# Three units of batch 1's first layer moved ahead of batch 0's second layer, high-part products first, and some layer heads in halves

## The chip, the cores and the metric

One core of one Trainium2 chip runs the kernel. The metric is the device time of one execution in microseconds (us); lower is better. A change of less than about 0.2% can't be told from none here. The engines are TensorE (PE; PEld is its weight load), VectorE (DVE), ScalarE (ACT), GpSimd (POOL) and SyncE (SP), each with its own instruction stream that runs in order, tied together by semaphores.

## What is computed

Four audio signals of 120000 samples go through six strided 1-D convolutions of 128 channels, each followed by a group norm over 32 groups of channels and the whole length, and by GELU. Then come a projection to 192, a linear-attention block and a feed-forward block, each with a residual.

```python
CONV_LAYERS = [(128, 10, 5), (128, 3, 2), (128, 3, 2), (128, 3, 2), (128, 3, 2), (128, 2, 2)]
def _block(x, cw, cb, gw, gb, stride):
    y = lax.conv_general_dilated(x, cw, (stride,), 'VALID', ...) + cb[None, :, None]
    yg = y.reshape(B, NUM_GROUPS, C // NUM_GROUPS * T)
    mu, var = yg.mean(axis=-1, keepdims=True), yg.var(axis=-1, keepdims=True)
    yn = ((yg - mu) * lax.rsqrt(var + EPS)).reshape(B, C, T)
    return jax.nn.gelu(yn * gw[None, :, None] + gb[None, :, None])
...
h = tok(x)                       # six blocks, then a projection to 192
h = h + attn(layernorm(h))       # linear attention, 12 heads
h = h + ffn(layernorm(h))
```

The norm is what orders the work: no output of a layer can go through GELU before the whole layer of that batch has been convolved and its statistics are known.

## The kernel before

Layer 0 needs no wait for a norm in the loop: its statistics are worked out ahead of time. Layers 1 to 5 are cut into **units** of eight rows of 125 positions (1000 input columns, 500 output columns); a layer 1 of one batch has 24 units, layer 2 has 12, layer 3 six, layer 4 three, layer 5 two. Layers 1 to 4 end with a small "final" slot of 125 columns. Units and finals of all batches stand in one list of 204 **slots**, written out by `plan()`; L2b0j3 below means layer 2, batch 0, unit 3. `number()` then gives each unit the slot in which its earlier stages are issued. The first unit of a layer and batch is its **head**: it waits for the coefficients of the layer before.

One unit goes through these stages:

- ACT: GELU from the layer before (`gelu`, L421) into `geluf`, which has two buffers (NG = 2), so a GELU waits for the low part of the unit two before it (`lo_done`). For layer 1 the input comes from `p_l`, layer 0's product, which PE makes in `first` (L731).
- POOL: a cast to float16, the **high part** (`high`, L349), into a ring `ringA`, `ringB` or `ringL`. For the second unit of a layer POOL first copies the head's edge rows (`wrap`, L345), which waits for the head's low part.
- DVE: GELU minus high part, the **low part** (`low`, L591).
- PE: the convolution (`conv`, L763): for each of three taps three products, high weight by high input, high weight by low input, low weight by high input. That is nine matmuls of 500 columns (six in layer 5), in tap order, all behind a wait on `lo_done`.
- ACT: eviction of the result from PSUM to `y` (L443), which for layers with a reader in flight waits until the batch before has been read. DVE: statistics of it (`bn_stats`, L634).

At the end of a layer DVE forms the moments (L598 to L601), PE sums groups of channels (`group`, L769, in PE's stream behind the conv of slot `group_at`), DVE and POOL form the coefficients (L606 to L617, L333). The weights and the set-up of the later transformer blocks are worked on between the slots of the last batches. While a layer 1 is being convolved, PE also turns the next batch's input (L673) and ACT keeps it (L431).

Ahead of the change, batch 1's first layer (stream A) and batch 0's second layer (stream B) alternate one by one right behind batch 0's first layer:

```python
for i in range(5):
    slots.extend([l2[2 * i], a[2 * i], l2[2 * i + 1], a[2 * i + 1]])
```

## Time and profile before

| what | value |
|---|---|
| median of 3 runs | 944.23 us (944.14 to 944.88) |
| profiled execution, its own time | 943.55 us |
| span of its trace | 941.8 us, so 1.75 us lie outside it |
| PE busy | 806.5 us, 86% of the span |
| DVE, ACT, POOL busy | 647.8 us (69%), 490.6 us (52%), 387.7 us (41%) |
| convolutions and their stages | from about 57 us to 593 us of the span |
| granted TensorE clock, mean | 0.942 of full speed |

Full speed is 2.4 GHz, and the other level of the clock is half of it. Busy shares are means over stages with different limits, so the rows below go by stage and by place.

### The profile page before, as it was taken

What the parts mean: (1) busy time and instruction counts of PE and PEld (TensorE: products, weight loads), DVE (VectorE), ACT (ScalarE), POOL (GpSimd) and SP (SyncE); (2) the same over time, 40 slices, a digit from 0 to 9 for tenths busy, and PEclk for the clock granted to TensorE, in tenths of its full rate; (3) what the DMA queues carried; (4) which work ended last, traced back from release to release, by engine and by line L of the source; (5) the groups of instructions that cost most, each with busy time, mean ns of one, the idle gap of its engine ahead of it and who ended that gap; (6) DMA issues with size and microseconds to landing.
All of it is one profiled execution on the core that took longest, in us unless ns stands there. A gap on an engine that the chain in (4) does not pass through costs nothing.

```text
span 941.8 us, 14280 instructions
## 1 busy us (share of the span) xinstructions
PE 806.5 (86%) x5212; PEld 527.3 (56%) x5212; DVE 647.8 (69%) x1291; ACT 490.6 (52%) x775; POOL 387.7 (41%) x367
## 2 busy tenths in 40 slices
PE   5788959999889998898997845779898999989996
PEld 5644525545445453444443322659797888877874
DVE  4859748888788887888778784677675835444442
ACT  0766748777577775776555542244343443233322
POOL 1046427765567655786345432155252330000000
PEclk9579979999999999999999986899997999999999
DMA  5000000000000000000000000100000000000000
GB/s 124 0 1 1 2 0 1 1 1 1 1 1 1 1 5 20 1 1 1 1 1 12 26 1 0 32 1 2 1 1 1 1 6 1 14 24 13 14 13 24
DMA packets 9410, 8.33 MB, mean 9 GB/s; under 512 B 4979, under 2 KB 7587, under 8 KB 9343
## 3 DMA queue, kind: packets, MB, share of 16 engines
q1 hardware_dynamic: 5887, 6.51, 2.5%
q10 hardware_dynamic: 3456, 0.93, 0.7%
q8 instruction: 42, 0.69, 0.3%
q14 instruction: 25, 0.20, 0.1%
HBM read 5.04 MB, written 2.30 MB: 8 GB/s over the span
## 4 chain that ended last, share of the span: by engine, by line
PE 59%; DVE 17%; issue 9%; POOL 7%; ACT 6%; DMA 1%; ACTq 0%; POOLq 0%; DVEq 0%
PE p_y L763 25%; PE bank L1703 14%; PE bank L1721 5%; PE p_l L731 3%; ACT geluf L421 3%; DVE ringA L591 3%; PE bank L1809 3%; PE bank L1745 2%; POOL ringA L349 2%; POOL ringB L349 2%; DVE ringB L591 1%; DMA y<-in_L_tok_cw 1%; DVE bstA L634 1%; PE bank L1747 1%; POOL gs L333 1%
## 5 line engine op out<-in xcount | busy, mean ns | idle before, releaser
L763 PE MATMUL p_y<-ringA,wT 128*128 128x500 f16 (+1 forms) x1095 | 255.0, 379 | 19.9 <-DVE ringA L591 19.8
L349 POOL CAST ringA<-geluf 128x1000 f16<-128x1000 f32 x117 | 160.5, 1373 | 99.3 <-ACT geluf L421 60.1
L763 PEld LDWEIGHTS p_y<-ringA,wT 128*128 128x128 f16 x1095 | 101.5, 98 | 132.3 <-DVE ringA L591 26.7
L443 ACT COPY y<-p_y 128x500 f32<-128x500 f32 (+1 forms) x204 | 110.7, 543 | 108.2 <-PE p_y L763 107.4
L591 DVE TENSOR_TENSOR ringA<-geluf,ringA 128x1000 f16<-128x1000 f32 x117 | 150.8, 1290 | 18.7 <-POOL ringA L349 17.8
L763 PE MATMUL p_y<-ringB,wT 128*128 128x500 f16 (+1 forms) x621 | 141.0, 372 | 20.0 <-DVE ringB L591 19.1
L421 ACT ACTIVATE geluf<-y,coef 128x1000 f32<-128x1000 f32 (+1 forms) x92 | 110.3, 1203 | 60.3 <-DVE ringA L591 23.7
L421 ACT ACTIVATE geluf<-p_l,coef 128x1000 f32<-128x1000 f32 x96 | 113.8, 1187 | 26.3 <-DVE ringA L591 20.4
L634 DVE BATCH_NORM_STATS2 bstA<-y 128x6 f32<-128x500 f32 (+2 forms) x124 | 80.4, 649 | 52.8 <-ACT y L443 51.3
L349 POOL CAST ringB<-geluf 128x1000 f16<-128x1000 f32 x63 | 88.1, 1398 | 65.0 <-ACT geluf L421 52.8
L763 PEld LDWEIGHTS p_y<-ringB,wT 128*128 128x128 f16 x621 | 57.7, 99 | 87.0 <-DVE ringB L591 25.1
L1135 POOL TENSOR_SCALAR q<-q 88x375 f32<-88x375 f32 x48 | 55.7, 1161 | 86.8 <-ACT q L1195 86.4
L591 DVE TENSOR_TENSOR ringB<-geluf,ringB 128x1000 f16<-128x1000 f32 x63 | 78.3, 1244 | 11.1 <-POOL ringB L349 10.7
L1721 PE MATMUL bank<-front,y 128*125 128x264 f16 (+2 forms) x432 | 70.0, 292 | 0.5 <-DVE shared L1551 0.5
L731 PE MATMUL p_l<-x0T,w0T 100*128 100x250 f16 x384 | 59.0, 278 | 13.2 <-ACT geluf L421 12.5
L1145 POOL TENSOR_TENSOR small<-small,mhalf 125x3 f32<-125x3 f32 x8 | 6.8, 854 | 137.4 <-DVE small L1481 137.4
L731 PEld LDWEIGHTS p_l<-x0T,w0T 100*128 100x128 f16 x384 | 37.1, 100 | 39.0 <-issue 17.5
L1721 PEld LDWEIGHTS bank<-front,y 128*125 128x125 f16 x432 | 54.8, 144 | 5.2 <-DVE shared L1551 1.2
L634 DVE BATCH_NORM_STATS2 bstB<-y 128x6 f32<-128x500 f32 (+2 forms) x72 | 43.9, 609 | 19.2 <-ACT y L443 18.9
L1195 ACT ACTIVATE q<-bank,small 88x375 f32<-88x375 f32 x48 | 27.3, 569 | 48.8 <-PE bank L1703 48.8
L1703 PE MATMUL bank<-w1T,shared 128*125 128x192 f32 x288 | 48.6, 328 | 1.5 <-ACT shared L1213 1.5
L1703 PEld LDWEIGHTS bank<-w1T,shared 128*125 128x125 f32 x288 | 46.7, 188 | 2.3 <-ACT shared L1213 2.3
(332 smaller groups left out, 1214.4 us busy)
## 6 DMA issues: line engine op xcount, KB each, us to landing
y<-in_x SPq DMA_DIRECT2D x2, 844.4 KB
out<-fcn SPq DMA_DIRECT2D x4, 281.2 KB
out<-fcn SPq DMA_DIRECT2D x3, 279.0 KB
y<-in_L_tok_cw ACTq DMA_DIRECT2D x4, 192.0 KB, 7.6
fcn<-in_L_ffn_w_fc SPq DMA_DIRECT2D x1, 576.0 KB, 3.9
front<-in_L_ffn_w_proj SPq DMA_DIRECT2D x1, 384.0 KB, 3.2
front<-in_L_attn_W_qkv SPq DMA_DIRECT2D x1, 288.0 KB, 2.7
front<-in_L_ffn_w_proj SPq DMA_DIRECT2D x1, 192.0 KB, 3.7
```

The costliest lines, as they stand in the source:

```text
L349: pool.tensor_copy(ring_rows(u, 0, 2, first_row(u)), split_ap(geluf, u)).then_inc(hi_done, 1)
L421: nc.scalar.activation(dst, src, GELU, bias=cf[:, 1:2], scale=cf[:, 0:1]).then_inc(gelu_done, 1)
L443: nc.scalar.copy(y_out(t), p_y[:, t.bank, 0:t.size]).then_inc(evac_done, 1)
L591: nc.vector.tensor_tensor(ring_rows(u, 1, 2, first_row(u)), split_ap(geluf, u), ring_rows(u, 0, 2, first_row(u)), ALU.subtract).then_inc(l ...
L634: stats = nc.vector.bn_stats(bst[t.stream][:, t.j * 6:t.j * 6 + 6], y[t.layer][:, t.j * OC + skip:t.j * OC + size])
L731: last = pe.matmul(p_l0[:, 2 * par + i // 2, (i % 2) * 2 * P:(i % 2 + 1) * 2 * P], w0T16[:, i, :], buf(x0T, TK, [[1, 2 * P]], off=u.j * 2 ...
L763: last = pe.matmul(o, lhs, rhs, start=(m == 0), stop=(m == len(ops) - 1))
L1135: pool.tensor_scalar(t, t, FEPS, None, ALU.add).then_inc(q_eps.sem, 1)
L1195: S.activation(q1T(b, g, half * HALF, HALF), bank[0:2 * M, QX, 0:HALF], ACT.Exp, scale=unscale[0:2 * M, 0:1]).then_inc(q_exp.sem, 1)
L1703: last = pe.matmul(out, lhs, rhs, start=(n == 0), stop=(n == len(pairs) - 1))
L1721: last = pe.matmul(bank[0:P, b0 + k, 0:nk], lhs, rhs[:, c0 + k * nk:c0 + (k + 1) * nk], start=first, stop=final)
L1809: last = pe.matmul(bank[0:P, MIXED[r % 2], g * 2 * VW:(g + 1) * 2 * VW], q1T(b, g, r * P, P), kvm[:, b % 2, g, :], start=True, stop=True)
```

## The change

Four edits.

1. In `plan()`, batch 1's units j0 to j2 of layer 1 (`ASIDE = 3`) stand ahead of batch 0's layer 2, and the other units of both are dealt out so that the list is the same as before from slot 43 on.
2. Their outputs can't go to `y[1]`, which still holds batch 0's layer 1, so they go to `y[4]`, unused then; a POOL copy of 1500 columns brings them back a few slots later (`brought_back`).
3. In every unit's convolution all products of the high input come first (six of nine, four of six in layer 5), behind a wait on `hi_done`; the products of the low input come last, behind a wait on `lo_done`.
4. Eight heads (layer 5 of every batch, layers 2 to 4 of batch 3, layer 2 of batch 0) go through GELU, cast and low part in two halves of 500 columns.

```diff
+        if b == 1:
+            slots.extend(a[0:ASIDE] + l2[0:2] + a[3:4] + l2[2:4] + a[4:5] + l2[4:5] + a[5:6] + l2[5:7] + a[6:7] + l2[7:8] + a[7:8])
+            slots.extend(l2[8:9] + a[8:9] + l2[9:10] + a[9:10])
-        for i in range(5):
+        for i in range(5 if b > 1 else 0):
...
+        u.halved = u.head and u.layer >= 2 and (u.batch == B - 1 or u.layer == 5 or u.layer == 2 and u.batch == 0)
...
+        u.aside = u.layer == 1 and u.batch == 1 and u.j < ASIDE and not u.final
+        u.read = 0 if u.aside else max(readers, default=0)
...
+        to = y[4] if u.aside else y[u.layer]
+        return to[:, u.j * OC:u.j * OC + u.size]
...
+            if u.halved:
+                pool.wait_ge(gelu_half, u.half)
+                if u.free:
+                    pool.wait_ge(conv_done, u.free)
+                pool.tensor_copy(half_rows(u, 0, 0), half_gelu(u, 0)).then_inc(hi_half, 1)
+                pool.wait_ge(gelu_done, u.g + 1)
+                pool.tensor_copy(half_rows(u, 0, 1), half_gelu(u, 1)).then_inc(hi_done, 1)
...
+            if t.c == back["at"] + 1:
+                pool.wait_ge(evac_done, back["written"])
+                pool.wait_ge(gelu_done, back["after"])
+                pool.tensor_copy(y[1][:, 0:ASIDE * OC], y[4][:, 0:ASIDE * OC]).then_inc(brought_back, 1)
...
+            if u.halved:
+                nc.scalar.activation(half_gelu(u, 0), src[:, 0:4 * P], GELU, bias=cf[:, 1:2], scale=cf[:, 0:1]).then_inc(gelu_half, 1)
+                nc.scalar.activation(half_gelu(u, 1), src[:, 4 * P:8 * P], GELU, bias=cf[:, 1:2], scale=cf[:, 0:1]).then_inc(gelu_done, 1)
...
+            if u.halved:
+                v.wait_ge(hi_half, u.half)
+                v.tensor_tensor(half_rows(u, 1, 0), half_gelu(u, 0), half_rows(u, 0, 0), ALU.subtract)
+                v.wait_ge(hi_done, u.g + 1)
+                v.tensor_tensor(half_rows(u, 1, 1), half_gelu(u, 1), half_rows(u, 0, 1), ALU.subtract).then_inc(lo_done, 1)
...
-                pe.wait_ge(lo_done, t.g + 1)
+                pe.wait_ge(hi_done, t.g + 1)
...
-                       for k in range(TAPS[n]) for wp, xp in ((0, 0), (0, 1), (1, 0))]
+                       for xp, wps in ((0, (0, 1)), (1, (0,))) for k in range(TAPS[n]) for wp in wps]
             for m, (o, lhs, rhs) in enumerate(ops):
+                if not t.final and m == 2 * TAPS[n]:
+                    pe.wait_ge(lo_done, t.g + 1)
```

On PE, at the end of batch 0's layer 1 (the final's last three matmuls read `wrapA`; `p_m` is the group sum; `ringA` with `wT1` is layer 1, `ringB` with `wT2` layer 2), there stood before:

```order
L763 MATMUL p_y<-wrapA,wT1 128x124 x3
L769 MATMUL p_m<-gs,quad 128x2 [waits gn_stat]
L763 MATMUL p_y<-ringB,wT2 128x500 [waits evac_done,lo_done]
L763 MATMUL p_y<-ringB,wT2 128x500 x8
L731 MATMUL p_l0<-x0T,w0T16 128x250 [waits gelu_done,t_kept]
L731 MATMUL p_l0<-x0T,w0T16 128x250 x3
```

and now, at the same place:

```order
L815 MATMUL p_y<-wrapA,wT1 128x124 x3
L723 MATMUL p_t<-ident16,front 100x125 [waits rest_split,t_kept]
L723 MATMUL p_t<-ident16,front 100x125
L815 MATMUL p_y<-ringA,wT1 128x500 [waits evac_done,hi_done]
L815 MATMUL p_y<-ringA,wT1 128x500 x5
L815 MATMUL p_y<-ringA,wT1 128x500 [waits lo_done]
L815 MATMUL p_y<-ringA,wT1 128x500 x2
L821 MATMUL p_m<-gs,quad 128x2 [waits gn_stat]
```

The group sum stands one unit later. Two more units of layer 1 follow it, and then the head of layer 2. Each convolution has its wait on the low part two thirds of the way through.

On ACT, at the same place, there stood before (L443 is an eviction, L421 a GELU, L431 the kept input):

```order
L443 COPY y1<-p_y 128x125 [waits conv_done]
L421 ACTIVATE geluf<-p_l0,coef0 128x1000 [waits lo_done,l0_done]
L421 ACTIVATE geluf<-y1,coef 128x1000 [waits lo_done,gn_coef]
L443 COPY y2<-p_y 128x500 [waits conv_done]
L421 ACTIVATE geluf<-y1,coef 128x1000 [waits lo_done] x2
```

and now (L487 is the eviction, L460, L461 and L463 are GELUs):

```order
L487 COPY y1<-p_y 128x125 [waits conv_done]
L473 CAST x0T<-p_t 100x250 [waits t_mm]
L487 COPY y4<-p_y 128x500 [waits conv_done]
L473 CAST x0T<-p_t 100x250 [waits t_mm]
L487 COPY y4<-p_y 128x500 [waits conv_done]
L460 ACTIVATE geluf<-y1,coef 128x500 [waits lo_done,gn_coef]
L461 ACTIVATE geluf<-y1,coef 128x500
L463 ACTIVATE geluf<-y1,coef 128x1000 [waits lo_done]
L463 ACTIVATE geluf<-p_l0,coef0 128x1000 [waits lo_done,l0_done]
L473 CAST x0T<-p_t 100x250 [waits t_mm]
L487 COPY y4<-p_y 128x500 [waits conv_done]
```

The head's GELU, now in two, stands behind the evictions of the first two units that were moved, and the eviction of the third stands behind three GELUs.

On POOL, at the last layer 5 of the program (batch 3; L349 is the cast, L333 the power of the norm), there stood before:

```order
L333 TENSOR_TENSOR gs<-gs,mhalf 128x1 [waits gn_var] x2
L349 CAST ringL<-geluf 128x1000 [waits conv_done,gelu_done]
L349 CAST ringL<-geluf 128x500 [waits conv_done,gelu_done]
L333 TENSOR_TENSOR gs<-gs,mhalf 128x1 [waits gn_var]
L1064 TENSOR_TENSOR y1<-y1 125x1152
```

and now:

```order
L357 TENSOR_TENSOR gs<-gs,mhalf 128x1 [waits gn_var] x2
L374 CAST ringL<-geluf 128x500 [waits conv_done,gelu_half]
L376 CAST ringL<-geluf 128x500 [waits gelu_done]
L381 CAST ringL<-geluf 128x500 [waits gelu_done,conv_done]
L357 TENSOR_TENSOR gs<-gs,mhalf 128x1 [waits gn_var]
```

The head's cast is two casts of half the columns, the first of which waits for the first half of the GELU alone.

## Rows read from the trace of the kernel before

**Rows 1.** Stages: window, length, busy us (instructions) of PE, PEld, DVE, ACT, POOL, PEclk, DMA.

```profile
497.00:513.00 16.00, 11.00 (x43) 4.15 (x44) 15.05 (x32) 10.63 (x15) 8.55 (x9) 1.00 0.06 17
553.00:594.00 41.00, 20.79 (x89) 9.97 (x88) 21.70 (x59) 11.52 (x18) 8.09 (x10) 0.66 0.00 0
...
122.40:136.10 13.70, 6.61 (x21) 3.15 (x22) 5.26 (x14) 3.27 (x4) 3.29 (x6) 0.50 0.00 1
```

**Rows 2.** Waits of PE, whole span: who waited for whom, us, times, longest.

```profile
PE p_y L763 <- DVE ringA L591: 19.8, 10, 6.8
PE p_y L763 <- DVE ringB L591: 19.1, 12, 5.7
```

**Rows 3.** Waits of ACT from 284 to 300 us.

```profile
ACT geluf L421 <- DVE ringB L591: 2.0, 4, 0.8
...
ACT y L443 <- PE p_y L763: 0.5, 1, 0.5
```

**Rows 4.** Chain that ended last: start, us, what.

```profile
103.94 1.93 PE p_y L763 x9
106.41 1.93 PE p_y L763 x9
...
142.54 3.86 PE p_y L763 x18
```

**Rows 5.** Timeline at the end of batch 0's layer 1: start, us, instruction, [idle before].

```profile
119.84 0.50 PE L763 MATMUL p_y<-ringA,wT 128*128 128x125 f16 x6
...
126.49 1.22 ACT L421 ACTIVATE geluf<-y,coef 128x1000 f32<-128x1000 f32 x1 [4.59 <-DVE coef L617]
...
127.77 1.02 POOL L349 CAST ringB<-geluf 128x1000 f16<-128x1000 f32 x1 [1.76 <-ACT geluf L421]
...
130.08 3.93 PE L763 MATMUL p_y<-ringB,wT 128*128 128x500 f16 x9 [5.69 <-DVE ringB L591]
...
134.85 2.69 PE L763 MATMUL p_y<-ringA,wT 128*128 128x500 f16 x9
...
139.90 2.10 PE L763 MATMUL p_y<-ringB,wT 128*128 128x500 f16 x9 [2.35 <-DVE ringB L591]
```

**Rows 6.** Timeline at the head of batch 1's layer 2.

```profile
243.16 1.02 POOL L349 CAST ringB<-geluf 128x1000 f16<-128x1000 f32 x1 [1.92 <-ACT geluf L421]
...
246.51 2.10 PE L763 MATMUL p_y<-ringB,wT 128*128 128x500 f16 x9 [2.28 <-DVE ringB L591]
```

**Rows 7.** Timeline at 148 us: a low part and a cast that overlap.

```profile
147.82 1.20 DVE L591 TENSOR_TENSOR ringA<-geluf,ringA 128x1000 f16<-128x1000 f32 x1
...
148.22 1.68 POOL L349 CAST ringB<-geluf 128x1000 f16<-128x1000 f32 x1 [0.43 <-ACT geluf L421]
```

**Rows 8.** Lines by form: ACT's and POOL's halves, and POOL's float32 work.

```profile
L421 ACT ACTIVATE geluf<-y,coef 128x500 f32<-128x500 f32 x4 | 3.2, 804 | 1.3 <-DVE ringA L591 1.2
...
L349 POOL CAST ringL<-geluf 128x500 f16<-128x500 f32 x4 | 2.4, 602 | 5.4 <-ACT geluf L421 5.3
...
L1064 POOL TENSOR_TENSOR y<-y 125x1152 f32<-125x1152 f32 x4 | 8.9, 2226 | 0.0
```

**Rows 9.** Timeline of the last two layers of batch 3.

```profile
560.03 1.02 POOL L349 CAST ringA<-geluf 128x1000 f16<-128x1000 f32 x1 [1.77 <-ACT geluf L421]
...
564.11 3.93 PE L763 MATMUL p_y<-ringA,wT 128*128 128x500 f16 x9 [6.78 <-DVE ringA L591]
...
569.15 2.29 DVE L591 TENSOR_TENSOR ringA<-geluf,ringA 128x1000 f16<-128x1000 f32 x2
...
570.39 3.93 PE L763 MATMUL p_y<-ringA,wT 128*128 128x500 f16 x9 [2.35 <-DVE ringA L591]
...
574.41 3.38 PE L763 MATMUL p_y<-ringA,wT 128*128 128x500 f16 x15
...
584.94 1.20 DVE L591 TENSOR_TENSOR ringL<-geluf,ringL 128x1000 f16<-128x1000 f32 x1 [2.37 <-POOL ringL L349]
...
586.20 2.68 PE L763 MATMUL p_y<-ringL,wT 128*128 128x500 f16 x6 [5.33 <-DVE ringL L591]
```

More of the change, by code:

```diff
@@ L33 @@
 AHEAD, AHEAD_LOW = 4, 3
+ASIDE = 3
 LEAD = {"A": 0, "B": 0, "L": 2}
@@ L127, in number @@
     units.sort(key=lambda u: (max(u.step, -1), u.ready == u.step, u.c))
+    for n, u in enumerate(u for u in units if u.halved):
+        u.half = n + 1
     low, limit = -1, [min([u.c - 1 for u in units[g:]] + [u.step for u in units[g + NG:]]) for g in range(len(units))]
@@ L176, in number @@
                    and v.j * UC + P < u.j * OC + u.size and v.j * UC + P + v.rows * P > u.j * OC]
-        u.read = max(readers, default=0)
+        u.aside = u.layer == 1 and u.batch == 1 and u.j < ASIDE and not u.final
+        u.read = 0 if u.aside else max(readers, default=0)
+        if u.aside:
+            back_after = max(readers)
         assert all(v.step < u.c for v in units if v.g < u.read)
-    return [u for u in units if u.step < 0], [u for u in units if u.low < 0], gn
+    back_c = min(u.c for u in units if u.step >= 0 and u.g + 1 >= back_after)
+    back = {"after": back_after, "at": back_c,
+            "written": max(u.c for u in units if u.aside) + 1, "read": [u for u in units if u.layer == 2 and u.batch == 1][0], "reused": [u for u in units if u.layer == 4][0]}
+    assert back["read"].step > back_c + 2 and back["reused"].c > back_c + 2
+    return [u for u in units if u.step < 0], [u for u in units if u.low < 0], gn, back
 def audio_tower(nc, x, w, par, t_in, out):
     slots = plan()
-    lead, lead_low, n_gn = number(slots)
+    lead, lead_low, n_gn, back = number(slots)
     N = len(slots)
@@ L290, in first_row, with half_rows, half_gelu @@
         return [[P, CH], [CH * P, 2], [1, P]] if u.layer == 1 else [[1, u.rows * P]]
+    def half_rows(u, plane, half):
+        return ring_rows(u, plane, 2 + 4 * half, [[1, 4 * P]])
+    def half_gelu(u, half):
+        return geluf[:, u.slot_g, 4 * P * half:4 * P * (half + 1)]
     def split_ap(t, u):
@@ L348, in high @@
                 pool.wait_ge(conv_done, u.free)
-            pool.tensor_copy(ring_rows(u, 0, 2, first_row(u)), split_ap(geluf, u)).then_inc(hi_done, 1)
+            if not u.halved:
+                pool.tensor_copy(ring_rows(u, 0, 2, first_row(u)), split_ap(geluf, u)).then_inc(hi_done, 1)
             if u.carry:
@@ L408, in gelu @@
                 act.wait_ge(gn_coef, u.coef_need)
+            if u is back["read"]:
+                act.wait_ge(brought_back, 1)
             if u.layer == 1:
@@ L440, in _ @@
                 act.wait_ge(gelu_done, t.read)
+            if t is back["reused"]:
+                act.wait_ge(brought_back, 1)
             if t.layer == 5 and t.head and t.batch:
```

16 lines of the change are left out of this document (9 added, 7 removed).

## Prediction

> **What bounds the kernel now.** I read the windows by stage first, then the chain of waits, then the timeline at the places that the change touches. The page's busy share of PE, 86%, is a mean over three kinds of stage, and an edit is worth something different in each.
>
> *PE sets the pace* over most of the layer 1 stretches. In the chain two convolutions follow each other as 18 matmuls in 3.86 us, 0.214 us each, with no gap although a wait for two or three semaphores lies between them [rows 4]. A layer 1 unit of batch 0 recurs every 2.47 us there (103.94, 106.41).
>
> *PE waits for a norm* at layer boundaries. The final of batch 0's layer 1 ends at about 120.5; the head of layer 2 starts at 130.08, after GELU (126.49), cast (127.77 to 128.79) and low part [rows 5]. The granted clock from 122.4 to 136.1 is 0.50, the lower of the two levels [rows 1], so the head's nine matmuls take 3.93 us and the next unit's 2.69, where 2.10 is usual [rows 5, 6]; and the second unit of layer 2 stalls PE for 2.35 more. The two later boundaries of this kind are shorter (PE idle 2.28 at the first, about as much at the other), because other work stands there [rows 6]. Near the end, 553 to 594 us, PE is busy for 20.8 of 41 us at a mean clock of 0.66 [rows 1]: a chain of head, cast, low part, convolution.
>
> *Others set the pace* in between. From 497 to 513 us DVE is busy 15.05 of 16 us [rows 1]. From 284 to 300 us ACT waits 2.0 us for low parts of `ringB` alone and only 0.5 for PE [rows 3]: there the loop GELU, cast, low part, next GELU over two buffers is as tight as PE. In both, a convolution that starts sooner changes little.
>
> **The change part by part, against the profiled execution's 943.55 us.**
>
> *Three units ahead.* They fill 3 x 2.47 = 7.4 us of the gap with work that has to be done anyway [rows 4]: -7.4. The head does not start much later for it. PE is through with the three and the group sum at about 120.5 + 7.4 + 0.6 + 0.9 (it waits for the moments behind the first of them) = 129.4. ACT's order puts the head's GELU behind the eviction of the second unit, at about 127.9 where 126.49 was; with halves (below) the head's cast ends near 130.5 against 128.79, and the matmuls begin there and not after the low part: 130.5 against 130.08, +0.45. With stalls of about 1 us in place of 9.6 the clock should stay at the upper level: -(3.93 - 2.10) - (2.69 - 2.10) = -2.4 [rows 5, 6]. The stall of 2.35 goes; what is late next is the eviction of the third unit, which now stands behind three GELUs on ACT, and the second unit of layer 2 needs its PSUM bank. I put that and the low parts queued behind it on DVE at 1.3: -1.05 net. Statistics of the moved units read `y[4]` and cost what they did.
>
> *The copy back* is new on POOL: 1500 columns, float32 to float32, between two casts. Nothing like it is in the trace. By the casts (1.02 us per 1000) it takes 1.5; by POOL's dearest float32 row, 2.226 us for 1152 columns, 2.9 [rows 5, 8]. It delays the casts behind it, and the GELUs that wait for their low parts. Units are cast up to four slots ahead of PE, so half may be hidden; I take 0.7, bounds 0 to 2.9. Both waits added for it on ACT stand 40 slots later, long done.
>
> Boundary: -7.4 + 0.45 - 2.4 - 1.05 + 0.7 = **-9.7**. It lasts, since PE sets the pace from there until about 230 us.
>
> *High-part products first.* The number of matmuls and weight loads is the same. A convolution that begins right after its low part (1.2 us behind the cast) may now begin after the cast, run six matmuls (1.29 us) under the low part, and has three left when it ends: at most 6 x 0.214 = 1.3 us saved where PE waits, and nothing where PE is the pace. Such savings don't add up over neighbouring units, because in the loop the low parts themselves come no sooner; a stretch gains once. PE waited for low parts 19.8 + 19.1 us in all, 22 times, most of it at the boundaries above [rows 2]; this is the ceiling, and far from the sum. I count: head of batch 1's layer 2, cast done at 244.18, low part just before 246.51, so the matmuls end at about 246.5 + 0.65 instead of 248.61, **-1.4** [rows 6]; batch 2's likewise, **-1.4**; 497 to 553 us, where DVE is the pace, **-0.4** (0 to 1.5).
>
> The end of batch 3 gains most, because matmuls there cost 3.93 / 9 = 0.437 us at the lower clock [rows 9]. Layer 4's head: cast done at 561.05, six matmuls to 563.7, low part just before 564.11 (DVE has other work until then), three more to 565.4 where it was 568.04: -2.6. The second unit follows at once; its low part comes 1.1 (eviction, statistics) plus 1.2 us after the first convolution's end, before its six are through, so it ends at 569.4 instead of 574.32: -4.9. The third ran partly at the upper clock already (15 matmuls in 3.38 us) and will not now: back to -3.9. Layer 5's head starts after its cast instead of 1.2 us later, less 0.35 for the halves: -0.9; the second unit, half as large, -0.6, half a low part of 1.20 [rows 9]. Sum **-5.4**.
>
> *Halves.* GELU on 500 columns takes 0.80 us against 1.22 for 1000, a cast 0.60 against 1.02 [rows 5, 8]: two halves cost 0.2 to 0.4 more per engine and head. What they could buy is that the second cast starts under the first low part. The rows say it can't: a cast issued at 148.22, while a low part ran until 149.02, took 1.68, that is 0.88 from the low part's end, against 1.02 alone [rows 5, 7]. So the second half's cast ends some 0.3 later than the whole cast did; this is the 0.35 above, once more in the 130.5, and lost in loops elsewhere. With the overlap the last head would gain 1.25 instead of 0.9.
>
> The Trainium skill, "SBUF — State Buffer", section "Who interferes with whom", has the rule: a DVE instruction with two SBUF inputs and a GpSimd instruction that reads SBUF exclude each other, whoever comes second blocks. By that rule the halves buy nothing on these two engines, and the trace agrees with it, 1.68 against 1.02.
>
> Total: -9.7 - 1.4 - 1.4 - 0.4 - 5.4 = -18.3, so 943.55 - 18.3 = 925.25. The median of the runs lies 0.7 above the profiled execution, so I forecast **926.0 us**, -1.9%; its own range is 921 to 930.
>
> **The rivals.**
>
> *Boundary worth half (0.17).* ACT's order of three GELUs ahead of an eviction, the copy and the denser mix of layer 2 units make the loop of low part and GELU the pace until slot 43, or the clock drops all the same. For it: PE was without a gap there, and the loop ran at nearly PE's speed further on [rows 3, 4]. Against it: three units less to do. The boundary gives -4 to -5: about 931.
>
> *More (0.15).* Convolutions that end sooner let evictions, statistics and the next low part come sooner also where I counted one gain per stretch. For it: 22 waits of 39 us together [rows 2]. Against it: ACT waits for low parts more than for PE [rows 3]. Another 4 to 9 us: 917 to 922.
>
> *High first does nothing (0.07).* If PE's results were never what the next stage waits for, only the boundary is left: 943.55 - 9.7 + 0.7 = 934.5. Against it: the chain through the last 40 us, where every convolution is followed at once by its eviction.
>
> *The wait inside a convolution costs (0.05); slower.* 188 units now have a wait between the sixth and seventh matmul (fourth and fifth in layer 5). If it broke the overlap of weight load and matmul each time, the price per unit lies between 0.06 us, the distance from a low part's end to the first matmul behind it (586.14 to 586.20), and about 0.2, one matmul [rows 4, 9]: 11 to 38 us. From 18.3 / 188 = 0.10 us on it eats the whole gain; at 0.2 the time is 944.2 - 18.3 + 38 = 964. Against it: 18 matmuls in 3.86 us across the wait that stands between two convolutions today [rows 4]. 
> **How the numbers follow.** Forecast 0.55 (921 to 930), half a boundary 0.17, more 0.15, high first without effect 0.07, slower by the wait 0.05, the rest 0.01 for no change. What a measurement of this kernel can tell is about 0.2%, 1.9 us: faster 0.93, same 0.02, slower 0.05. The range of 918 to 935 takes in the forecast, the half boundary, nearly all of the seventh and most of the better case, with the copy's 0 to 2.9 and the 0 to 1.5 of the DVE stretch, and leaves out the slower case and the far end of the better one.
>
> **What would show it.** Right: the head of batch 0's layer 2 starts at 129 to 131 us with three layer 1 units ahead of it, at a granted clock of 1.0 until 140; the same unit of slot 45 comes 9 to 11 us sooner; in the last layers a convolution starts at its cast's end; convolutions without late inputs still take 1.93 us for nine. Wrong: nine matmuls of 2.0 us or more with a gap after the sixth though the low part was long there; POOL's copy of more than 3 us; PE idle at 131 to 140 by more than 2 us; a last stretch that is no shorter than 40 us.

## The result, and the profile after

| | before | after |
|---|---|---|
| median, same chip | 944.18 us (943.96 to 944.88, 4 runs) | 929.36 us (926.89 to 933.37, 4 runs) |
| ratio | | 0.9846 (95%: 0.981 to 0.9881) |
| profiled execution, its own time and span | 943.55 and 941.8 us | 933.37 and 931.6 us |

The change makes the kernel faster, by 1.5%; 926.0 us was forecast, with a range of 918 to 935. The execution profiled is the slowest of the four. Two later profiles of the same kernel have spans of 924.8 and 922.6 us, and that scatter, larger than most terms of the sum, has a part of its own below. Here and below the ratios leave out executions more than 1.5% above the fastest of the same kernel, while medians and ranges take in all.

The windows by stage, in the columns of [rows 1]: first the last layers of batch 3, which end 10 us sooner, then the same stretch at the end of batch 0's layer 1. The first window begins about 6 us earlier in the program than that of [rows 1]. From the same place to the end of the last convolution it is 33.8 us (548.9 to 582.7), where before it was 40.1 (553 to 593.1).

```profile
543.10:583.20 40.10, 23.27 (x102) 10.82 (x103) 27.81 (x76) 15.10 (x24) 13.21 (x17) 0.75 0.00 0
...
122.40:136.10 13.70, 10.39 (x55) 4.77 (x54) 9.47 (x21) 6.73 (x11) 6.04 (x7) 1.00 0.00 1
```

The first thing to see is the second row: PE is busy for 10.4 us of 13.7 where it was for 6.6, and the granted clock is 1.00, the upper of the two levels, where it was 0.50. The waits of PE over the whole span, as in [rows 2]:

```profile
PE p_l L781 <- ACT geluf L463: 13.2, 10, 2.3
PE p_y L815 <- ACT y L487: 12.7, 24, 1.4
...
PE p_y L815 <- POOL ringL L376: 4.4, 1, 4.4
...
PE p_y L815 <- POOL ringA L376: 3.3, 1, 3.3
PE p_y L815 <- DVE ringA L641: 3.1, 2, 1.7
PE p_y L815 <- DVE ringB L641: 3.1, 7, 0.7
```

Low parts of `ringA` and `ringB` keep PE waiting for 6.2 us instead of 38.9. Part of that has become a wait for casts, 11.1 us in four pieces (4.4 and 3.3 of them in these rows), and a wait for evictions on ACT has grown from 1.0 us in 4 pieces to 12.7 in 24. The wait at the top, of layer 0's product for a GELU, was there before with 12.5. The timeline at the boundary, which answers to [rows 5] (L815 is a convolution, L821 the group sum, L376 the second half of the head's cast, L638 its low part, L487 an eviction):

```profile
121.11 2.09 PE L815 MATMUL p_y<-ringA,wT 128*128 128x500 f16 x9
...
124.78 0.38 PE L821 MATMUL p_m<-gs,quad 128*128 128x2 f32 x2 [1.58 <-DVE gs L651]
...
125.56 2.09 PE L815 MATMUL p_y<-ringA,wT 128*128 128x500 f16 x9
...
127.61 2.09 PE L815 MATMUL p_y<-ringA,wT 128*128 128x500 f16 x9
...
129.67 0.68 DVE L636 TENSOR_TENSOR ringB<-geluf,ringB 128x500 f16<-128x500 f32 x1 [0.69 <-POOL ringB L374]
129.72 1.08 POOL L376 CAST ringB<-geluf 128x500 f16<-128x500 f32 x1
...
130.87 2.10 PE L815 MATMUL p_y<-ringB,wT 128*128 128x500 f16 x9 [1.17 <-POOL ringB L376]
...
132.95 0.59 ACT L487 COPY y<-p_y 128x500 f32<-128x500 f32 x1
...
133.68 1.45 PE L815 MATMUL p_y<-ringB,wT 128*128 128x500 f16 x6 [0.28 <-ACT y L487]
134.16 1.18 DVE L641 TENSOR_TENSOR ringB<-geluf,ringB 128x1000 f16<-128x1000 f32 x1
...
135.38 1.22 ACT L463 ACTIVATE geluf<-y,coef 128x1000 f32<-128x1000 f32 x1 [1.85 <-DVE ringB L641]
135.41 0.81 PE L815 MATMUL p_y<-ringB,wT 128*128 128x500 f16 x3 [0.28 <-DVE ringB L641]
...
136.51 0.55 ACT L487 COPY y<-p_y 128x500 f32<-128x500 f32 x1
...
137.21 1.02 PE L815 MATMUL p_y<-ringA,wT 128*128 128x500 f16 x4 [0.88 <-ACT y L487]
```

Three units of layer 1 stand ahead of the head, which starts at 130.87, at its cast's end, and takes 2.10 us and not 3.93. The second half of its cast took 1.08 us where 0.60 is usual [rows 8]: it waited for the low part of the first half beside it. The eviction of the third moved unit comes at 132.95, 3.25 us after its convolution. PE waits three times there: 0.28 us for this eviction, 0.28 for the low part that stands behind its statistics on DVE, and 0.88 for the eviction of the head (136.51), which stands on ACT behind a GELU that waited for the same low part.

The timeline of the last two layers of batch 3, as in [rows 9]:

```profile
556.90 2.68 PE L815 MATMUL p_y<-ringA,wT 128*128 128x500 f16 x6 [3.31 <-POOL ringA L376]
560.12 5.64 PE L815 MATMUL p_y<-ringA,wT 128*128 128x500 f16 x12 [0.54 <-DVE ringA L638]
...
565.95 2.62 PE L815 MATMUL p_y<-ringA,wT 128*128 128x500 f16 x15
...
576.37 2.68 PE L815 MATMUL p_y<-ringL,wT 128*128 128x500 f16 x6 [4.44 <-POOL ringL L376]
581.24 1.43 PE L815 MATMUL p_y<-ringL,wT 128*128 128x250 f16 x6 [2.19 <-POOL ringL L381]
```

The head's six high-part products run under its low part, the other three follow 0.54 later, and the second unit's nine follow at once; PE's wait of 2.35 between the two units is gone.

Where the time went is read best as an account of PE. The stretch from the end of L1b0j0 to the end of L2b0j10 holds the same convolutions in both kernels. It is shown in three windows, which end with the final of layer 1, with the start of layer 2's head and with L2b0j10; first before:

```profile
61.04:120.51 59.47, 56.99 (x347) 31.02 (x344) 47.84 (x49) 42.73 (x68) 32.00 (x27) 1.00 0.00 1
120.51:130.08 9.57, 0.59 (x3) 0.50 (x3) 6.57 (x16) 2.57 (x3) 2.94 (x4) 0.60 0.00 1
130.08:181.58 51.50, 49.15 (x251) 24.30 (x252) 36.87 (x40) 36.98 (x50) 35.24 (x26) 0.94 0.00 1
```

and after:

```profile
60.99:120.86 59.87, 57.39 (x353) 31.69 (x350) 48.66 (x49) 43.70 (x69) 32.53 (x29) 1.00 0.00 1
120.86:130.87 10.01, 7.11 (x40) 3.33 (x38) 7.59 (x19) 5.64 (x10) 4.87 (x5) 1.00 0.00 1
130.87:173.92 43.05, 40.37 (x210) 19.48 (x211) 35.43 (x37) 32.05 (x44) 34.83 (x26) 1.00 0.00 1
```

The length less PE's busy time, the number behind it, is PE's idle time. Ahead of the gap it is 2.48 in both; in the gap 8.98 before and 2.90 after (-6.08); behind it 2.35 and 2.68 (+0.33). Busy time over all three is 106.73 and 104.87 (-1.86). Together -7.6, where the prediction had -9.7.

The -1.86 is not the clock alone. Nine matmuls take 2.09 us by themselves but recur every 1.93 [rows 4], so each stop of PE adds 0.16 us to its busy time, and behind the head it now stops more often. Counted from the start of each matmul to that of the next, as what is beyond the usual length at full speed, the account is sharper: the same matmuls lost 3.1 us to the lower clock before and 0.2 after (-2.9), and to waits 2.7 and 2.6 ahead of the gap (-0.2), 9.5 and 3.5 in it (-6.0), 2.4 and 3.9 behind it (+1.45). That is -7.6 again. The rows bear out the clock's part: before, the head, layer 0's product and two transposes behind it took 4.77 us (130.08 to 134.85), and the same work 2.64 at full speed (139.90 to 142.54) [rows 4, 5]; with the next unit's 2.69 against 2.09 this alone is 2.7.

### The profile page after: what moved, and what is told of

Read it like the earlier page. It is cut to its first block, busy times and chain, and to the rows that moved or that the text cites. A ratio compares the mean times of both kernels' runs of the same rounds, so it can differ in the third digit from the quotient of the medians.

```text
span 931.6 us, 14312 instructions
## 1 busy us (share of the span) xinstructions
PE 810.3 (87%) x5212; PEld 526.9 (57%) x5212; DVE 648.6 (70%) x1299; ACT 491.1 (53%) x783; POOL 392.9 (42%) x376
## 4 chain that ended last, share of the span: by engine, by line
PE 54%; DVE 18%; issue 10%; POOL 9%; ACT 7%; DMA 1%; ACTq 0%; POOLq 0%; DVEq 0%
PE p_y L815 19%; PE bank L1755 14%; PE bank L1773 5%; POOL ringB L381 4%; DVE ringA L641 3%; ACT geluf L463 3%; PE bank L1861 3%; PE p_l L781 3%; POOL ringA L381 3%; PE bank L1797 2%; DVE ringB L641 2%; DMA y<-in_L_tok_cw 1%; PE bank L1667 1%; DVE bstA L684 1%; PE bank L1799 1%
## 5 line engine op out<-in xcount | busy, mean ns | idle before, releaser
L815 PE MATMUL p_y<-ringA,wT 128*128 128x500 f16 (+1 forms) x1095 | 255.8, 379 | 16.6 <-ACT y L487 8.8
L381 POOL CAST ringA<-geluf 128x1000 f16<-128x1000 f32 x114 | 156.2, 1372 | 87.1 <-ACT geluf L463 45.3
L815 PEld LDWEIGHTS p_y<-ringA,wT 128*128 128x128 f16 x1095 | 100.7, 98 | 131.5 <-issue 21.1
L641 DVE TENSOR_TENSOR ringA<-geluf,ringA 128x1000 f16<-128x1000 f32 x114 | 148.1, 1301 | 19.0 <-POOL ringA L381 18.3
L487 ACT COPY y<-p_y 128x500 f32<-128x500 f32 (+1 forms) x204 | 110.4, 542 | 92.1 <-PE p_y L815 91.7
L815 PE MATMUL p_y<-ringB,wT 128*128 128x500 f16 (+1 forms) x621 | 141.8, 372 | 7.2 <-DVE ringB L641 3.1
L463 ACT ACTIVATE geluf<-p_l,coef 128x1000 f32<-128x1000 f32 x96 | 113.8, 1186 | 27.8 <-DVE ringA L641 21.8
L463 ACT ACTIVATE geluf<-y,coef 128x1000 f32<-128x1000 f32 (+1 forms) x84 | 100.9, 1201 | 50.6 <-DVE ringB L641 24.4
L815 PEld LDWEIGHTS p_y<-ringB,wT 128*128 128x128 f16 x621 | 57.7, 99 | 74.3 <-issue 12.9
```

The costliest lines, as they stand in the source:

```text
L381: pool.tensor_copy(ring_rows(u, 0, 2, first_row(u)), split_ap(geluf, u)).then_inc(hi_done, 1)
L463: nc.scalar.activation(dst, src, GELU, bias=cf[:, 1:2], scale=cf[:, 0:1]).then_inc(gelu_done, 1)
L487: nc.scalar.copy(y_out(t), p_y[:, t.bank, 0:t.size]).then_inc(evac_done, 1)
L641: v.tensor_tensor(ring_rows(u, 1, 2, first_row(u)), split_ap(geluf, u), ring_rows(u, 0, 2, first_row(u)), ALU.subtract).then_inc(lo_done, 1)
L815: last = pe.matmul(o, lhs, rhs, start=(m == 0), stop=(m == len(ops) - 1))
```

## What one profile says of another

The executions of these kernels scatter by more than the terms to be told apart: on the chips of the experiments the kernel before ran at 938 to 955 us, the changed one at 924 to 934. So each experiment is read twice, by its median and by its trace. In the trace the end of a convolution is start plus duration of its last matmul, and the lengths between such ends repeat within 0.1 us from execution to execution wherever the granted clock is the same. The table gives each length as the difference to that in the trace of before, in us ("again" is the last profile of the changed kernel, e12_again, called undisturbed below):

| from the end of ... to that of ... | before | after | again | e2 moved units | e3 high first | e4 halves | e5 no halves | e8 low at start |
|---|---|---|---|---|---|---|---|---|
| L1b0j0 to L1b1j15, the boundary | 139.84 | -7.62 | -7.78 | -7.52 | -3.33 | +0.77 | -7.62 | -7.64 |
| to L2b1j0, a head | 47.73 | -0.04 | -1.47 | -0.02 | -1.43 | -0.04 | -1.47 | -0.02 |
| to L1b2j15 | 70.28 | +1.08 | +1.10 | 0.00 | +1.14 | -0.02 | +1.11 | +0.01 |
| to L2b2j0, a head | 48.89 | -1.62 | -2.63 | +0.28 | -1.29 | +0.19 | -2.63 | +0.23 |
| to L2b2j10 | 50.64 | +0.93 | +0.92 | 0.00 | +0.97 | -0.02 | +0.95 | +0.03 |
| to L2b3j0 | 59.74 | +2.22 | +0.57 | +0.01 | +2.17 | -0.01 | +0.57 | +0.01 |
| to L5b2j0 | 77.66 | +0.99 | +0.92 | -1.41 | -1.35 | -0.71 | +0.26 | -0.64 |
| to L5b3j1, the last layers | 37.25 | -6.29 | -5.90 | -1.44 | -6.41 | -1.00 | -6.59 | -1.06 |
| sum | 532.03 | -10.35 | -14.27 | -10.10 | -9.53 | -0.84 | -15.42 | -9.08 |
| the rest, after the last convolution | 348.73 | +0.20 | -3.84 | +2.16 | +2.02 | -1.98 | -2.11 | -2.31 |

Two executions of one and the same kernel, "after" and "again", differ by 9.0 us of span, and the table says where: 3.9 in the convolutions, 4.0 behind them, 1.0 ahead of the first. The last goes with the clock at the start of the program, whose first stretch at the lower level is 34.1 us long in "after" and 30.7 in "again" (37.5 in e1, whose first convolution ends 2.1 us behind that of "again"). The others are the clock too: three stretches of the table hold 1.43, 1.01 and 1.65 of the 3.9, and each has a piece at the lower level in "after" and none in "again". The windows of "after" ahead of and in two stretches at the lower level,

```profile
221.90:231.90 10.00, 7.93 (x48) 3.83 (x46) 8.55 (x15) 6.30 (x10) 3.52 (x5) 1.00 0.01 2
231.90:235.30 3.40, 3.40 (x10) 1.27 (x9) 1.48 (x8) 0.33 (x1) 0.54 (x1) 0.50 0.02 5
...
703.00:713.00 10.00, 8.97 (x39) 7.05 (x40) 2.06 (x6) 3.13 (x6) 2.31 (x2) 0.50 0.00 0
```

and of "again" at the same places of the program:

```profile
220.70:230.70 10.00, 7.94 (x48) 3.84 (x46) 8.55 (x15) 6.30 (x10) 3.52 (x5) 1.00 0.01 2
230.70:234.10 3.40, 3.40 (x18) 1.50 (x17) 2.16 (x9) 1.75 (x3) 0.54 (x1) 1.00 0.02 5
...
698.00:708.00 10.00, 8.80 (x75) 7.61 (x74) 4.79 (x14) 3.94 (x9) 3.47 (x3) 1.00 0.00 0
```

In the 10 us ahead of the first of them PE did the same 48 matmuls in 7.93 and 7.94 us; then the clock stood at half speed for 3.4 us in the one (10 matmuls) and at full speed in the other (18). So the place of such a stretch is not set by the program alone, and no edit can be credited with it. The other two of "after" are at 351 and 420 us; before had one at 358. The lower clock in the last layers (0.66 in [rows 1], 0.75 in the longer window above) was there in every profile.

## The experiments

All were timed in five rounds beside the kernel before. Ratios are to it, with the 95% interval. Slots 23, 31, 45 and 53 of the expectations are L1b0j23, L2b0j2, L2b0j10 and L1b1j15 of the changed kernel.

**e1_again and e12_again: the changed kernel unchanged.** e1 ran beside e2 to e4, e12 beside e9 to e11.

> The changed kernel once more, unchanged, for a second trace. Theory: the work is the same in every execution and only the granted clock differs, so the times lie between 926 and 933 us again and the places where the clock is at its lower level differ from the first trace (there at 232, 420 and 505 us, which the kernel before does not have). Rival: the lower clock sits at the same places each time, because the order of the work sets it; then the two traces agree within 1 us.

> The changed kernel unchanged, on the chip of the three other runs of this call, for their medians to be compared with. By its earlier runs 927 to 931; from the end of slot 23 to the end of slot 45 it should take what it took before within 0.1 us, and the granted clock should be at its lower level in other places than in the earlier profiles between 200 and 520 us and after 600 us.

Measured: 928.67 us (926.57 to 933.45), ratio 0.9805 (0.9749 to 0.9861), and 927.63 (924.3 to 933.5), 0.982 (0.976 to 0.988). From the end of L1b0j23 to that of L2b0j10 the three profiles of this kernel take 53.56, 53.57 and 53.57 us (62.00 before). The times are as expected. As e1 was expected to show, the lower clock stands at other places than in "after"; but e1 and e12 have it at the same places of the program, where e12 was expected to have others. The two agree within 0.1 us in every stretch of the table, and of the 2.2 us between their spans 2.1 lie ahead of the first convolution.

**e2_reorder: only the moved units and the copy back.**

```diff
-        u.halved = u.head and u.layer >= 2 and (u.batch == B - 1 or u.layer == 5 or u.layer == 2 and u.batch == 0)
+        u.halved = False
...
-                pe.wait_ge(hi_done, t.g + 1)
+                pe.wait_ge(lo_done, t.g + 1)
...
-                       for xp, wps in ((0, (0, 1)), (1, (0,))) for k in range(TAPS[n]) for wp in wps]
+                       for k in range(TAPS[n]) for wp, xp in ((0, 0), (0, 1), (1, 0))]
...
-                if not t.final and m == 2 * TAPS[n]:
-                    pe.wait_ge(lo_done, t.g + 1)
```

> Only the three units ahead and the copy back; tap order and one wait on the low part as before, no halves. Theory: the boundary of batch 0 is worth 8 us whatever the convolutions do, so 936 us, and the times scatter by less than 1 us as those of before. Rival: without the early start of the head the layer 2 units behind it stall longer, so only 4 to 5 us remain, 939.5. Second rival: the shift of the later work alone brings the lower clock at other places, so the times scatter by several us.

Measured: 935.73 us (932.43 to 937.12), ratio 0.9862 (0.9808 to 0.9916). By the table -7.52 at the boundary, and behind it no more than 0.3 either way until L2b3j0: the gain lasts, as predicted. The times scatter by 4.7 us and not by less than 1; those of before, beside it, scatter by 14, so the scatter does not come with this edit.

**e3_high: only the order of the products with the later wait on the low part.**

> Only the product order and the later wait on the low part; slots as before, no halves. Theory: 6 us from the last 40 us and about 1 us from the boundaries of batches 0 to 2, so 937 us, less what the clock takes back. Rival: a wait inside the convolution costs about as much as it gives, 943 to 946 us. If the clock follows this edit, the times scatter by several us here and not with the three units alone.

Measured: 935.34 us (930.47 to 945.86), 0.9841 (0.978 to 0.9902). The last layers gain 6.4. At the boundary of batch 0 it gains 3.3 by itself, where 1 was expected for three boundaries together; part of it is the clock, at its lower level for 6.8 us there and for 13.7 before. Beside the moved units it adds only another 0.1 to 0.3: both fill the same gap. At L2b1 and L2b2 it has the gain at the head and loses most of it in the next stretch.

**e4_halves: only the halved heads.**

> Only the eight heads in halves; slots and product order as before. Theory: the second cast and the first low part exclude each other, so the low part of a head ends 0.2 to 0.5 us sooner at most and ACT and POOL pay 0.2 to 0.4 us each: 943 to 944.5 us, no change. Rival: the halves pipeline, a head's low part ends 1 us sooner at three or four heads that PE waits for, 940 to 941 us.

Measured: 942.1 us (938.99 to 948.05), 0.9954 (0.9918 to 0.999). The convolutions are 0.8 us shorter, and 1.0 of that stands in the last layers, where e2, without halves, has 1.4: in this trace the halves gave nothing.

**e5_no_halves: the changed kernel with whole heads** (`u.halved = False`).

> The changed kernel with every head whole again (edits 1 to 3 stay). My theory: the second half's cast can't run beside the first half's low part, so the halves only add about 0.3 us between a head's GELU and the end of its cast. Without them the head of batch 0's layer 2 starts 0.2 to 0.4 us sooner after its coefficients, and the stretch from layer 4's head of batch 3 to the end of the convolutions is the same or up to 0.7 us shorter; the median is 926 to 930. Rival: the halves let the convolution's high part products start sooner where a head is waited for; then the last stretch is 1 us or more longer and the median 930 to 932.

Measured: 928.28 us (925.88 to 934.46), 0.9859 (0.9813 to 0.9904). The boundary is as long as with halves within 0.2 us: the head of batch 0's layer 2 starts 0.35 us sooner, as expected, and the unit behind it gives 0.52 back. The last layers are 0.3 to 0.7 shorter, and so, by 0.7, is the stretch ahead of them, which holds two halved heads. The timeline of PE at their heads:

```profile
552.53 2.68 PE L815 MATMUL p_y<-ringA,wT 128*128 128x500 f16 x6 [3.44 <-POOL ringA L381]
...
571.44 2.68 PE L815 MATMUL p_y<-ringL,wT 128*128 128x500 f16 x6 [4.10 <-POOL ringL L381]
```

PE waits 4.10 us for the last head's cast, and 4.44 with halves: the 0.35 of the prediction. The first head has no such gain.

**e6_copy_twice: the copy of 1500 columns done twice.**

```diff
+                pool.tensor_copy(y[3][:, 0:ASIDE * OC], y[4][:, 0:ASIDE * OC])
                 pool.tensor_copy(y[1][:, 0:ASIDE * OC], y[4][:, 0:ASIDE * OC]).then_inc(brought_back, 1)
```

> The changed kernel with the copy of 1500 columns done twice in a row (the first one into columns of y[3], unused then). My theory: the copy stands in the loop of GELU, cast and low part, which has little to spare around it, and the low part beside it is held up as well; one more copy of 1.4 us moves slots 35 to 45 back by 1 to 2.5 us. Rival: units are cast far enough ahead for it to be hidden; then slot 45 ends within 0.3 us of the changed kernel's place.

Measured: 932.33 us (928.8 to 936.69), 0.9898 (0.9861 to 0.9935). From L1b0j23 to L2b0j10 it is 1.78 us longer than the changed kernel. The timelines of DVE and POOL there:

```profile
144.37 2.40 DVE L642 TENSOR_TENSOR ringB<-geluf,ringB 128x1000 f16<-128x1000 f32 x1 [0.32 <-POOL ringB L381]
```

```profile
144.29 1.44 POOL L404 COPY y<-y 128x1500 f32<-128x1500 f32 x1
145.67 2.40 POOL L405 COPY y<-y 128x1500 f32<-128x1500 f32 x1
```

A copy takes 1.44 us. The low part issued under the first one ends 1.0 behind that copy's end, and the second copy ends 1.3 behind the low part's: each waited for the other. The copy is in the loop, and not hidden, as expected.

**e7_evac_first: the eviction of the third moved unit ahead of a GELU.**

```diff
-        u.step = max(u.c - AHEAD, min(u.c - 1, u.ready + 1))
+        late = 1 if (u.layer, u.batch, u.j) == (1, 1, ASIDE) else 0
+        u.step = max(u.c - AHEAD + late, min(u.c - 1, u.ready + 1))
```

> The changed kernel with one GELU, that of batch 1's layer 1 unit j3, issued one slot later, so that the eviction of the third moved unit stands ahead of it on ACT. My theory: this eviction is what the second unit of batch 0's layer 2 and the unit behind it wait for (0.3, 0.3 and 0.9 us in the changed kernel); they go, slot 31 ends about 1.1 us sooner, and slot 45 and what follows too: median about 928. Rival: the loop of GELU, cast and low part around the copy sets the pace from slot 33 to 37, and gives it back; then slot 31 ends sooner but slot 45 ends at the same place within 0.3 us.

Measured: 932.25 us (929.92 to 934.73), 0.9889 (0.9848 to 0.9931), and from L1b0j23 to L2b0j10 1.5 us longer than the changed kernel. A miss. `number()` works out a low part's slot from the slots of the GELUs behind it, so the head's low part moved too. On DVE:

```profile
131.12 0.68 DVE L685 BATCH_NORM_STATS2 bstA<-y 128x6 f32<-128x500 f32 x1 [2.55 <-ACT y L488]
131.72 0.66 DVE L637 TENSOR_TENSOR ringB<-geluf,ringB 128x500 f16<-128x500 f32 x1
```

DVE sat 2.55 us in front of the statistics, whose eviction stands behind the head's GELUs, with the head's low part ready behind them in its stream. This run shows something else by the way: with no low part beside it, the second half's cast takes 0.60 us and not 1.08, and the head starts 0.48 sooner.

**e9_evac_mended: the same, with the low parts where they were.** The plan's low parts go by the old slot:

```diff
+        u.by = u.step - late
...
-    low, limit = -1, [min([u.c - 1 for u in units[g:]] + [u.step for u in units[g + NG:]]) for g in range(len(units))]
+    low, limit = -1, [min([u.c - 1 for u in units[g:]] + [u.by for u in units[g + NG:]]) for g in range(len(units))]
```

> The run with the GELU of unit j3 one slot later, mended: there the low part of layer 2's head had moved a slot too, on DVE behind the statistics of the third moved unit (DVE idle 2.55 us in front of them, the head's convolution stopped for 1.59 us after its sixth matmul). Here the low parts stay where the changed kernel has them, and only the GELU moves. My theory: the eviction of the third moved unit then ends about 1.3 us sooner, the low part of the second unit of layer 2 too, and slot 31 ends about 1.1 us sooner than in the changed kernel, counted from the end of slot 23; slot 45 too by 0.5 to 1.1. Rival: the loop around the copy sets the pace, and slot 45 ends within 0.3 us of its place.

Measured: 928.87 us (926.9 to 929.9), 0.982 (0.9766 to 0.9875). Slot 31 and slot 45 end 0.31 sooner than in the changed kernel, not 1.1. From the timeline of that place:

```profile
130.61 0.58 ACT L489 COPY y<-p_y 128x500 f32<-128x500 f32 x1
...
132.65 1.03 POOL L383 CAST ringA<-geluf 128x1000 f16<-128x1000 f32 x1
132.74 1.99 DVE L643 TENSOR_TENSOR ringB<-geluf,ringB 128x1000 f16<-128x1000 f32 x1 [0.83 <-POOL ringB L383]
```

Counted from the head's start, the eviction comes 2.0 us sooner, and the low part of layer 2's second unit starts 1.1 sooner; but it now meets a cast on POOL, and takes 1.99 us and not 1.18. Of 1.1 us won, 0.8 were lost there, and PE's wait of 0.88 for the head's eviction, which hangs on that low part, stays.

**e10_copy_late: the copy at slot 47.** `if t.c == 47:` in place of `if t.c == back["at"] + 1:`.

> The changed kernel with the copy of 1500 columns issued at slot 47 and not at slot 34, where layer 1 units stand alone and are cast 2 to 4 us ahead of PE. My theory: the copy costs in its place what the second copy cost, 1.3 to 1.8 us; at slot 47 it costs nothing, so slot 45 ends 1.2 to 1.8 us sooner, counted from the end of slot 23, and slot 53 too. Rival: PE and the loop of GELU, cast and low part leave it no gain at slots 33 to 37 (the first copy was hidden and only a second one shows): slot 45 ends within 0.4 us of its place.

Measured: 928.25 us (925.54 to 931.76), 0.9826 (0.9768 to 0.9884). L2b0j10 ends 1.20 us sooner, counted from L1b0j23: this is what the copy costs in its place. It was not free at slot 47, though: 0.59 is lost again by L1b1j15.

**e11_together: e5, e9 and e10 in one.**

> Heads whole, the eviction of the third moved unit ahead of the GELU, the copy at slot 47. If the three add up: from the end of slot 23 to the end of slot 53 it is 2 to 3 us shorter than in the changed kernel, the last stretch 0.3 to 0.7 us shorter, and the median 2 to 4 us below that of the changed kernel on this chip. If they cover the same loop, the stretch to slot 53 gains no more than the better one alone.

Measured: 928.92 us (926.32 to 942.5), 0.9825 (0.9759 to 0.989). Boundary -8.46, against -7.78 in "again", and last layers -6.60, against -5.90, so 0.7 better in each; against that stands +2.23 to L2b3j0, where the clock was lower as in "after". From slot 23 to slot 53 it gains 0.8 us and not 2 to 3, about the sum of what the three gave there alone (+0.2, -0.3 and -0.6). The median can't be told from 927.63 beside it. No version here beats the changed kernel by more than its scatter.

**e8_low_at_start: the new order of products, with the whole convolution waiting for the low part.**

```diff
-                pe.wait_ge(hi_done, t.g + 1)
+                pe.wait_ge(lo_done, t.g + 1)
...
-                if not t.final and m == 2 * TAPS[n]:
-                    pe.wait_ge(lo_done, t.g + 1)
```

> The changed kernel with its order of products, but with the wait on the low part at the start of each convolution, as before the change. My theory: all that the new order gives comes from starting ahead of the low part; without it the stretch from layer 4's head of batch 3 to the end of the convolutions takes 6 to 7 us longer, the head of batch 0's layer 2 starts 1 us later, and the median is 935 to 938. Rival: the order in itself (two products in a row on one input) makes a convolution faster, or the wait in its middle costs; then the last stretch is within 2 us of the changed kernel's, or nine matmuls without a late input take other than 2.09 us as recorded.

Measured: 933.66 us (931.36 to 940.01), 0.9913 (0.9878 to 0.9948). Heads and last layers are back at what they are without the order (-0.02, +0.23, -1.06). The last layers take 4.8 to 5.2 us longer than in the changed kernel, where 6 to 7 was expected, and the head of batch 0's layer 2 starts 0.7 later, where 1 was. The last layers of this run:

```profile
556.25 3.93 PE L813 MATMUL p_y<-ringA,wT 128*128 128x500 f16 x9 [6.86 <-DVE ringA L638]
562.54 3.40 PE L813 MATMUL p_y<-ringA,wT 128*128 128x500 f16 x9 [2.35 <-DVE ringA L641]
```

PE's wait of 2.35 between the first two units is back, to the hundredth that of [rows 9]. So the order gives only by the earlier start. That the wait in the middle takes nothing is seen where it is met in time: nine matmuls take 2.09 us with it and without it. The boundary is as long in both kernels within 0.15 us, so the earlier start of its head is given back there.

## Why it came out so, by the prediction's steps

The direction, the places and most of the mechanisms were right. The sum was -18.3, the medians give -14.8, and the undisturbed profile -14.3 over the convolutions. The time lies between the forecast and the rival of half a boundary, though the boundary itself gave far more than that rival's 4 to 5; what is missing is spread over several terms. Of the signs named, one failed: slot 45 comes 7.7 us sooner, not 9 to 11. PE is idle for 1.4 us between 131 and 140, and POOL's copy takes 1.43.

**Boundary: -9.7 forecast, -7.6 to -7.8 measured; the largest miss.** Three of its terms were mis-sized. *Units and head start*, -7.4 and +0.45, came to -6.0 in the gap: PE is busy there for 7.11 us after and 0.59 before, so the three units fill 6.5, not 7.4. The 2.47 at which they recur holds layer 0's products as well, and those are issued four slots ahead of their unit, not with it. The head's own start was right, 130.87 against 130.5. *The clock*, -2.4, gave -2.9: the prediction counted the two convolutions, but layer 0's product and the transposes between them ran at the lower level too. *Stalls and copy* came out worst: the waits behind the head were to fall by 0.35 and rose by 1.45. Around the head the sum had 1.3, and the waits are 0.44, 0.44 and 1.03 (the idle times of 0.28, 0.28 and 0.88 with 0.16 each). The copy costs 1.2 (e10) and not 0.7: a low part takes 2.40 us beside it, and POOL's next instruction waits for that low part (e6).

**High-part products first at L2b1 and L2b2: -1.4 each forecast.** The step "a stretch gains once" failed, in what it took a stretch to keep. The head gained 1.47, as worked out, and the next stretch gave 1.10 back. e2 and e8, without the early start, show neither. The reason stands on DVE. Its rows at that place, from "again":

```profile
245.62 0.40 DVE L667 SCALAR_TENSOR_TENSOR coef<-gs,pars 128x1 f32<-128x1 f32 x1
245.95 1.19 DVE L641 TENSOR_TENSOR ringB<-geluf,ringB 128x1000 f16<-128x1000 f32 x1
```

and before:

```profile
254.58 0.49 DVE L617 SCALAR_TENSOR_TENSOR coef<-gs,pars 128x1 f32<-128x1 f32 x1 [0.17 <-issue]
255.00 1.19 DVE L591 TENSOR_TENSOR ringB<-geluf,ringB 128x1000 f16<-128x1000 f32 x1
```

This is L2b1j2's low part, behind layer 4's coefficients. It comes 9.05 us sooner than before, and the final of batch 1's layer 1, which stands ahead of the head, ends 9.01 sooner. So against the work ahead of the head this low part moved by 0.04 us, not by the head's 1.47, and PE, earlier at the head, waits four slots later: 0.34 us for it, then 0.69 and 0.26 for ACT, whose work stands behind the GELU that waited for it. In e2, without the early start, it stands at the same distance from that final, 20.38 us. What stays is about 0.4 us. At L2b2 0.9 of the gain is given back in the same way; the -2.63 at its head holds more than the order, since before had a stretch at the lower clock at 358 us and this profile has none there. In "after", e3, e7 and e9, which have one too, it is -1.0 to -1.6, and 0.9 of it is given back in each. So of the -1.7 kept there in "again" about 1.0 is the clock, and that it comes near the forecast is luck.

**497 to 553 us: -0.4 forecast, nothing found.** The stretch to L5b2j0 settles it where the halves are the same. With whole heads it is -1.41 without the early start (e2) and -1.35 with it (e3); with halves it is -0.64 (e8) and -0.64 (e9, e10). (What all of them gain is a stretch at the lower clock that before has at 525 us.) So the early start gives nothing there, as the low end of the prediction's 0 to 1.5 had it, and the halves cost 0.7, which was not in the sum (e5 against "again", +0.26 and +0.92, has the same 0.7). The rest is the clock: "after", "again", e1 and e5 to e7 have it at the lower level for 6.8 us near 500 us, between the ends of L2b3j9 and L2b3j10, and are 1.6 longer than e9 and e10 or, with whole heads, than e3. No profile without both the moved units and the early start has this piece; whether they bring it stays open.

**The stretch to L2b3j0: not in the sum, and 0.57 longer** in each profile with the early start and no lower clock there, 0.01 without the early start. The timeline of "again" there (L1137 is set-up work of the transformer):

```profile
411.08 2.88 DVE L641 TENSOR_TENSOR ringA<-geluf,ringA 128x1000 f16<-128x1000 f32 x1
...
411.22 0.71 POOL L1137 TENSOR_SCALAR_AFFINE_SELECT front<-front 128x528 f16<-128x528 f16 x1
...
411.88 1.01 POOL L381 CAST ringA<-geluf 128x1000 f16<-128x1000 f32 x1
...
415.38 0.59 PE L781 MATMUL p_l<-x0T,w0T 100*128 100x250 f16 x4 [2.25 <-ACT geluf L463]
```

The low part took 2.88 us where 1.20 is usual: it ends 1.07 behind the cast's end. Before, it took 1.63 at this place and got in ahead of the cast. In "again" the next GELU waited for it, and PE, with layer 0's next product behind that GELU, for 2.25 us, where before it waited for 1.01 at this place. So a convolution that comes sooner can also cost, by what its low part meets.

**Last layers: -5.4 forecast, -5.9 and -6.3 measured.** Kernels without the early start have -1.0 to -1.4 there, by a better clock than before had, so the order's own share with halves is 4.8 to 5.3. The first two steps of layer 4 and the last two of layer 5 are to be seen in the rows above. The third unit did not go back to the lower clock as I had feared (15 matmuls in 2.62 us, 3.38 before), and the prediction's -3.9 there was too cautious. Not in the sum: the second unit of batch 2's layer 5, the first in this stretch, comes 0.4 to 0.8 later.

**Halves: no gain forecast, none found**, and by e5 a loss of 0.3 to 0.7 in the last layers and of 0.7 ahead of them. By the Trainium skill, "SBUF — State Buffer", section "Who interferes with whom", DVE's second port pair is GpSimd's too and is held by one of them at a time. The trace agrees: 1.08 us for the second half's cast beside a low part, 0.60 for the same cast in e7, where that low part comes later; and for low parts 1.99, 2.40 and 2.88 beside one or more POOL instructions, 1.18 alone.

**The wait inside a convolution: the slower rival is refuted.** Nine matmuls with the wait met in time take 2.09 us, as before. Where it is met late, the seventh matmul starts 0.07 us behind the low part's end (134.16 + 1.18 = 135.34, and 135.41), as the first one did before (0.06).

**The other rivals.** *More* is refuted at L2b1, where not even one gain per stretch is kept. *High first does nothing* had 934.5 us, about where e2 came out (935.73); the 5 us that the order gives in the last layers refute it.

**Faster by 1.5%** against 1.9%: the interval of the ratio leaves no doubt of the sign.

## What to carry to other kernels

A stage that starts sooner keeps its gain only if the next thing it will wait for starts sooner as well: follow the in-order streams of the other engines a few units on, and ask which of their instructions hang on the stage that was moved and which on older work. When work is moved into a gap, count what PE does in the gap before and after by windows, not the interval at which the work recurs; and count waits from start to start, since busy time hides a part of each. Moving one instruction in a planned order can move others through the plan's rules, so read the order of every engine again. Where executions scatter by a clock that no edit controls, compare lengths between fixed points of the traces; here they repeat within 0.1 us, while the medians of five rounds differ by 1 to 2.

## What was not expected of the hardware

- Three executions of one kernel had spans of 931.6, 924.8 and 922.6 us. The clock fell to half speed for 3.4 us in one of them and not in another behind the same 48 matmuls in the same 10 us, and a stretch of 10 us at half speed late in the program was there in one and not in another. What decides it stays open.
- A DVE low part issued next to several POOL instructions in a row waited for all of them: 2.88 us, of which the last 1.07 lie behind a select and a cast. Before, with POOL 0.26 us earlier against it, the same low part got in ahead of the cast and took 1.63. To give the low part inputs that don't meet POOL's was not tried.
